# A switch stage that sorts its tokens by expert on the chip

### What is the reference?

```python
def _L1_ffn_ref(x, switch_w, switch_b, w1, b1, w2, b2):
    E, F = (8, 512)
    t = x.reshape(-1, d)
    logits = t @ switch_w + switch_b
    route_prob = jax.nn.softmax(logits, axis=-1)
    route_prob_max = jnp.max(route_prob, axis=-1)
    routes = jnp.argmax(route_prob, axis=-1)
    out = jnp.zeros_like(t)
    for e in range(n_experts):
        h = jax.nn.gelu(t @ w1[e] + b1[e])
        y = h @ w2[e] + b2[e]
        mask = (routes == e)[:, None]
        out = jnp.where(mask, y, out)
    out = out * route_prob_max[:, None]
...
x = x + jnp.tanh(g_ffn[1]) * _L1_ffn_ref(_layernorm(x, axis=-1), ...)
```

### What does the change do?

Class `Switch` takes the place of `Experts(self, "f1")`. All 32 tiles are normalised and routed first. With matrix products by tables of ones the kernel counts the tokens of each expert and gives every token a slot, such that each expert's tokens begin at a multiple of 128; 39 tiles of 128 slots always suffice. GpSimd scatters the normalised rows with 32 indirect DMAs (128 rows of 512 bytes each) to a buffer in memory that was cleared at the start of the kernel; SyncE reads it back in four chunks. Each of the 39 tiles then runs with the weights of one expert, found by an index that TensorE and VectorE load in a register; products are in fp32 with the tokens as the stationary side. The results go to memory in four chunks, 32 indirect DMAs gather them in the tokens' order, and VectorE adds them to X.

```diff
+SLOT_TILES = TILES + E1 - 1
...
+class Switch:
+    CHUNK = 10
...
+    def tensor(self, pe):
...
+        def turn(j):
+            i = j // self.CHUNK
+            if j % self.CHUNK == 0:
+                pe.wait_ge(s[f"sorted{i}"], past[f"sorted{i}"] + 16)
+            at_least(pe, s["xT"], j - 1, past["xT"])
+            pe.transpose(k.bank[j % 2][:, 0:P], self.sorted(j), ident).then_inc(s["xTp"], 1)
+
+        def up(j, e):
+            pe.wait_ge(s["xT"], past["xT"] + j + 1)
+            at_least(pe, s["biased"], j - 1, past["biased"])
+            pe.matmul(k.bank[2 + j % 2][:, :], self.at(f"xT{j % 2}"), up_w[:, bass.ds(e * F1, F1)],
+                      start=True, stop=True).then_inc(s["up"], 1)
+
+        def turn_hidden(j):
+            pe.wait_ge(s["hid"], past["hid"] + j + 1)
+            at_least(pe, s["hidT"], j - 1, past["hidT"])
+            for f in range(F1 // P):
+                last = pe.transpose(k.bank[4 + j % 2][:, f * P:(f + 1) * P],
+                                    self.at(f"hid{j % 2}")[:, f * P:(f + 1) * P], ident)
+            last.then_inc(s["pT"], 1)
+
+        def down(j, e):
+            pe.wait_ge(s["hidT"], past["hidT"] + j + 1)
+            at_least(pe, s["Y"], j - 1, past["Y"])
+            for f in range(F1 // P):
+                last = pe.matmul(k.bank[6 + j % 2][:, 0:P], self.at(f"hidT{j % 2}")[:, f * P:(f + 1) * P],
+                                 down_w[:, bass.ds(e * F1 + f * P, P)], start=(f == 0), stop=(f == F1 // P - 1))
+            last.then_inc(s["y"], 1)
...
+        places()
+        pe.wait_ge(k.loaded["f1"], 16 * k.loads["f1"])
+        pe.wait_ge(s["owner"], past["owner"] + 1)
+        owner = {}
+        for j in range(SLOT_TILES + 3):
+            if j < SLOT_TILES:
+                owner[j] = pe.value_load(self.owner(j), min_val=0, max_val=E1 - 1)
+                turn(j)
+            if 1 <= j <= SLOT_TILES:
+                up(j - 1, owner[j - 1])
+            if 2 <= j <= SLOT_TILES + 1:
+                turn_hidden(j - 2)
+            if j >= 3:
+                down(j - 3, owner[j - 3])
...
+    def scalar(self, act):
...
+        for j in range(SLOT_TILES + 2):
+            if j < SLOT_TILES:
+                turned(j)
+            if j >= 2:
+                turned_hidden(j - 2)
+            if 1 <= j <= SLOT_TILES:
+                gelu(j - 1)
...
+    def vector(self, dve):
...
+        def bias(j):
+            e = dve.value_load(self.owner(j), min_val=0, max_val=E1 - 1)
+            dve.wait_ge(s["up"], past["up"] + j + 1)
+            at_least(dve, s["hid"], j - 1, past["hid"])
+            dve.tensor_tensor(self.at(f"pre{j % 2}"), k.bank[2 + j % 2][:, :], self.at("b1")[:, bass.ds(e * F1, F1)],
+                              ALU.add).then_inc(s["biased"], 1)
+            return e
...
+        stats(0)
+        for g in range(GROUPS):
+            if g < GROUPS - 1:
+                stats(g + 1)
+            normalise(g)
+        choose()
+        slots()
...
+        for j in range(SLOT_TILES + 2):
+            if j < SLOT_TILES:
+                owner[j] = bias(j)
+            if j >= 2:
+                keep(j - 2, owner[j - 2])
+        for t in range(TILES):
+            add(t)
...
+    def gpsimd(self, pool):
...
+        pool.wait_ge(k.s_cleared, 16 * len(self.chunks()))
+        pool.wait_ge(s["slots"], past["slots"] + 1)
+        for t in range(TILES):
+            pool.indirect_dma_start(k.sorted_dram, bass.IndirectOffsetOnAxis(slot[:, t:t + 1], 0), self.rows(t), None)\
+                .then_inc(s["sent"], 16)
+        pool.wait_ge(s["sent"], past["sent"] + 16 * TILES)
+        pool.wait_ge(s["stored"], past["stored"] + 16 * len(self.chunks()))
+        for t in range(TILES):
+            pool.indirect_dma_start(self.rows(t), None, k.results_dram, bass.IndirectOffsetOnAxis(slot[:, t:t + 1], 0))\
+                .then_inc(s[f"back{t // 8}"], 16)
+
+    def sync(self, sp):
...
+        sp.wait_ge(s["sent"], past["sent"] + 16 * TILES)
+        for i, (a, b) in enumerate(self.chunks()):
+            sp.dma_start(self.at("sorted")[:, a * D:b * D].rearrange("p (j d) -> p j d", d=D),
+                         k.sorted_dram[a * P:b * P, :].rearrange("(j p) d -> p j d", p=P)).then_inc(s[f"sorted{i}"], 16)
+        for a, b in self.chunks():
+            sp.wait_ge(s["Y"], past["Y"] + b)
+            sp.dma_start(k.results_dram[a * P:b * P, :].rearrange("(j p) d -> p j d", p=P),
+                         self.at("sorted")[:, a * D:b * D].rearrange("p (j d) -> p j d", d=D)).then_inc(s["stored"], 16)
...
-                        Experts(self, "f1"), WholeAttention(self), Choices(self), Attention(self, "x3"), Mixture(self)]
+                        Switch(self), WholeAttention(self), Choices(self), Attention(self, "x3"), Mixture(self)]
...
         if n == 0:
+            empty = self.X[:, TILES:TILES + 1, :]
+            sp.wait_ge(self.s_prepared, 2)
+            for a, b in self.program[4].chunks():
+                sp.dma_start(self.sorted_dram[a * P:b * P, :].rearrange("(j p) d -> p j d", p=P),
+                             empty.broadcast_to([P, b - a, D])).then_inc(self.s_cleared, 16)
```

More of the change, by code:

```diff
@@ L59, in __init__, with within @@
             self.width += n
+    def within(self, name, widths):
+        start = self.at[name][0]
+        for inner, n in widths:
+            self.at[inner] = (start, start + n)
+            start += n
     def __call__(self, tile, name):
@@ L1329, in sync, with expert_constants @@
         pass
+def expert_constants():
+    c = np.zeros((P, SORT_W.width), np.float32)
+    row = np.arange(P)
+    SORT_W(c, "before")[:] = row[:, None] < row[None]
+    tile, expert = np.arange(TILES * E1) // E1, np.arange(TILES * E1) % E1
+    for half in range(2):
+        own_tile, own = half * (P // E1) + row // E1, row % E1
+        SORT_W(c, f"earlier{half}")[:] = (own[:, None] == expert[None]) & (own_tile[:, None] < tile[None])
+    SORT_W(c, "same")[:] = (row % E1)[:, None] == np.arange(E1)[None]
+    SORT_W(c, "first")[:] = E1 - np.arange(E1)[None]
+    SORT_W(c, "start")[:] = np.arange(SLOT_TILES + 1)[None] * P
+    SORT_W(c, "ones")[:] = 1.0
+    return c
@@ new lines, with __init__, chunks, at @@
+class Switch:
+    CHUNK = 10
+    def __init__(self, k):
+        self.k = k
+        n = SLOT_TILES
+        self.s, self.past = k.signals(
+            {"stats": GROUPS, "rstd": GROUPS, "xn": GROUPS, "lnT": GROUPS, "hT": GROUPS, "logits": GROUPS, "e": 1, "exp": 1,
+             "chosen": 1, "counts": 1, "kept": 1, "places": 1, "slots": 1, "owner": 1, "sent": 16 * TILES,
+             "xT": n, "xTp": n, "up": n, "biased": n, "hid": n, "pT": n, "hidT": n, "y": n, "Y": n,
+             "tables": 32, "stored": 16 * len(self.chunks())}
+            | {f"sorted{i}": 16 for i in range(len(self.chunks()))} | {f"back{i}": 8 * 16 for i in range(4)})
+        self.gate = ATT_W(k.att_w, "switch")
+        self.logits_at = k.bank[2][:, 0:TILES * E1]
+    def chunks(self):
+        return [(a, min(a + self.CHUNK, SLOT_TILES)) for a in range(0, SLOT_TILES, self.CHUNK)]
+    def at(self, name):
+        return SW_BUF(self.k.work, name)
+    def by_tile(self, name):
+        return self.at(name).rearrange("p (t e) -> p t e", t=TILES)
+    def tensor(self, pe):
+        k, s, past = self.k, self.s, self.past
+        ident = CONST(k.const, "ident")
+        up_w, down_w = k.arena_b[:, 0:E1 * F1], k.arena_b[:, E1 * F1:2 * E1 * F1]
+        def turn_tokens(n):
+            pe.wait_ge(s["xn"], past["xn"] + n + 1)
+            at_least(pe, s["hT"], n - 1, past["hT"])
+            for c in range(TPG):
+                last = pe.transpose(k.bank[n % 2][:, c * P:(c + 1) * P], self.rows(n * TPG + c), ident)
+            last.then_inc(s["lnT"], 1)
+        def logits(n):
+            pe.wait_ge(s["hT"], past["hT"] + n + 1)
+            for c in range(TPG):
+                at = (n * TPG + c) * E1
+                last = pe.matmul(self.logits_at[:, at:at + E1], k.hT[n % 2][:, c * P:(c + 1) * P], self.gate,
+                                 start=True, stop=True)
+            last.then_inc(s["logits"], 1)
+        def places():
+            mark = self.at("mark")
+            pe.wait_ge(s["tables"], past["tables"] + 32)
+            pe.wait_ge(s["chosen"], past["chosen"] + 1)
+            for half in range(2):
+                last = pe.matmul(k.bank[3][:, half * P:(half + 1) * P], mark[:, half * P:(half + 1) * P],
+                                 self.table("ones"), start=True, stop=True)
+            last.then_inc(s["counts"], 1)
+            pe.wait_ge(s["kept"], past["kept"] + 1)
+            counts = [self.at("counts")[:, half * P:(half + 1) * P] for half in range(2)]
+            n = TILES * E1
+            pe.matmul(k.bank[4][:, 0:n], self.table("before"), mark, start=True, stop=False)
+            pe.matmul(k.bank[4][:, 0:n], counts[0], self.table("earlier0"), start=False, stop=False)
```

(185 more changed lines are left out.)

### What does the profiler show before the change?

How to read it: one execution, slowest core, us unless ns; L and a number is a source line. 1 busy time by engine, 2 the same in 40 slices (tenths; PEclk the granted TensorE clock), 3 DMA queues, 4 the chain that set the end, 5 groups by cost and what they waited for, 6 DMA issues and landing times.

```text
span 2502.4 us, 50843 instructions
## 1 busy us (share of the span) xinstructions
PE 2166.2 (87%) x17050; PEld 1677.5 (67%) x17050; DVE 1654.9 (66%) x4529; ACT 1089.1 (44%) x1867; POOL 461.7 (18%) x743
## 2 busy tenths in 40 slices
PE   6886688779999899799999986777898599999998
PEld 3454344568888556699999963444465588888888
DVE  6996788877777688533222246777887766666664
ACT  3654356522333377344444432222575243344443
POOL 3432344200000244000000002433453000000000
PEclk9998899989999999899999997978899699999999
DMA  2010000000000003000000011000000000000000
GB/s 82 14 68 1 1 1 0 1 1 1 0 0 0 15 17 138 1 1 0 0 0 0 0 39 30 1 0 0 22 13 1 1 1 1 1 1 1 1 0 35
DMA packets 7124, 30.55 MB, mean 12 GB/s; under 512 B 840, under 2 KB 848, under 8 KB 5840
## 3 DMA queue, kind: packets, MB, share of 16 engines
q1 hardware_dynamic: 6992, 28.96, 3.3%
HBM read 26.86 MB, written 2.10 MB: 12 GB/s over the span
## 4 chain that ended last, share of the span: by engine, by line
PE 57%; DVE 21%; issue 11%; DVEq 7%; ACT 2%; POOL 2%; DMA 1%; POOLq 0%; ACTq 0%; SPq 0%
PE psum L1205 13%; PE psum L117 6%; PE psum L119 6%; PE psum L118 6%; PE psum L183 5%; PE psum L1610 4%; DVE top L444 3%; PE psum L208 2%; PE psum L196 2%; PE psum L1599 2%; DVEq L457 2%; DVE psum L441 2%; DVE work L1691 2%; DVEq L442 1%; PE psum L245 1%
## 5 line engine op out<-in xcount | busy, mean ns | idle before, releaser
L628 POOL TENSOR_TENSOR rstd<-veps,minus_half 128x4 f32<-128x4 f32 x78 | 78.9, 1011 | 1473.4 <-DVE veps L621 1183.4
L1274 DVE SCALAR_TENSOR_TENSOR X<-psum,work,X 128x128 f32 (+1 forms) x512 | 144.8, 344 | 309.8 <-PE psum L1205 303.4
L183 PE MATMUL psum<-work 128*64 128x512 f32 x1024 | 256.6, 625 | 40.4 <-DVE work L494 27.6
L582 POOL TENSOR_SCALAR work<-work,const,zero 128x256 f32<-128x256 f32 x488 | 278.4, 584 | 0.2 <-issue 0.2
L1205 PEld LDWEIGHTS psum<-arena_b,work 128*128 128x128 f32 x2048 | 238.3, 192 | 4.9
L1205 PE MATMUL psum<-arena_b,work 128*128 128x128 f32 x2048 | 238.7, 275 | 0.0
L1247 ACT ACTIVATE work<-psum,arena_b 128x512 f32<-128x512 f32 x256 | 169.6, 688 | 152.7 <-PE psum L119 150.9
L117 PE MATMUL psum<-HThigh,f_high 128*128 (+1 forms) x512 | 216.4, 423 | 20.6 <-DVE work L1296 17.5
L1650 ACT ACTIVATE work<-psum 128x384 f32<-128x384 f32 (+1 forms) x192 | 102.6, 535 | 278.7 <-PE psum L119 278.7
L119 PE MATMUL psum<-HThigh,w_low 128*128 (+1 forms) x512 | 203.7, 398 | 0.0
L118 PE MATMUL psum<-HTlow,f_high 128*128 (+1 forms) x512 | 203.7, 398 | 0.0
(11 more groups left out here) (250 smaller groups left out, 4127.7 us busy)
## 6 DMA issues: line engine op xcount, KB each, us to landing
work<-ctx_t_dram SPq DMA_DIRECT2D x32, 256.0 KB, 2.9
arena_b<-f_w_dram SPq DMA_DIRECT2D x2, 2056.0 KB
arena_a<-f_w_dram SPq DMA_DIRECT2D x2, 2016.0 KB, 18.3
arena_a<-f_w_dram SPq DMA_DIRECT2D x2, 1536.0 KB, 8.3
X<-x_dram SPq DMA_DIRECT2D x1, 2048.0 KB, 12.7
work<-ctx_n_dram SPq DMA_DIRECT2D x8, 256.0 KB, 3.8
out_dram<-X SPq DMA_DIRECT2D x1, 2048.0 KB, 6.3
att_w<-att_w_dram SPq DMA_DIRECT2D x1, 1342.5 KB, 7.2
```

The lines of the kernel that those rows point to most:

```text
L183: last = pe.matmul(k.bank[2 * (c % 2) + n][b * S:(b + 1) * S, :], k.QT[gp][:, at:at + S], k.Kblk[c // 2][:, 2 * (c % 2) + b, n * 8:(n + 1) ...
L582: last = pool.tensor_scalar(k.Kblk[half][:, :, h, :], src, CONST(k.const, "head")[:, h:h + 1], k.zero[:, 0:1], ALU.mult, ALU.add)
```

### How fast was the old version?

| what | us |
|---|---|
| time, median of 3 runs | 2506.07 (2504.26 to 2509.34) |
| span of the profiled execution | 2502.4 |
| TensorE busy | 2166.2 (87%) |
| VectorE busy | 1654.9 (66%) |
| ScalarE busy | 1089.1 (44%) |
| GpSimd busy | 461.7 (18%) |
| first and last start of the gelu of f1, L1247 | 1041.1 and 1466.4 |

### What was expected?

The switch stage was taken as bound by TensorE; 43 + 51 + 140 + 51 = 285 us would replace 440, 155 us less, nothing changing outside. Forecast 2350 us, between 2310 and 2420.

### Faster or slower?

Change in run time: -8.8%.

The changed kernel takes 2284.97 us (median of 4 runs, 2282.77 to 2288.58) against 2505.16 us for the kernel before (4 runs, 2503.66 to 2509.34): ratio 0.9121, 95% interval 0.9108 to 0.9134.

The account below looks back on a forecast made before the run.

Parts of the forecast that it names:

- four pieces: New switch stage: routing, scatter with read-back, 39 tiles, and last store with gather run one after the other, 285 us.
- stage before: Old switch stage: TensorE computes all eight experts for every token, about 440 us with its first group.
- routing: Start of the new stage: all tokens at once, VectorE setting the pace, then some 25 small dependent operations, 43 us.
- scatter and read-back: After routing: 32 indirect scatters from GpSimd, 42 us, plus 9 us until the first 640 KB chunk is back.
- 39 tiles, filling and draining: Loop over sorted tiles: 3.4 us each, 133 us, and 7 us of filling and draining.
- last store, gather, additions: End of the new stage: last store, 32 indirect gathers and last additions, 4 + 42 + 5 us.
- the stages ahead and behind: Kernel outside the switch stage: nothing should change; the new clearing store lies early, under the first attention.
- the price of a tile: One turn of the tile loop: 3.4 us, with TensorE's 2.75 us plus register loads and waits.
- register loads and waits: Tile loop: added to TensorE's 2.75 us a tile to reach 3.4 us.
- 2.75 us of matrix work: TensorE per tile: five transposes, one 512-column fp32 product (1.02 us) and four 128-column products (0.91 us).
- each indirect DMA of 128 rows: Scatter and gather: 1.3 us of GpSimd each, estimated from a small GpSimd operation at 1.01 us.
- strongest way to the other side: Scatter and gather: over 4 us per indirect DMA, 64 taking 260 us, kernel about 2530 us; slower given 0.06.

### Why was the prediction right in its direction and too small?

The main cause of the measured outcome: the switch stage no longer computes all eight experts for every token, but 39 pairs of one tile and one expert in place of 256. TensorE is busy 118.6 us in the stage in place of 435.0, and the stage takes 228.6 us in place of 445.2, which is 216.6 us of the 221.9 between the two profiled spans. The price for it is 95.7 us in which the tokens are sorted through memory and brought back and TensorE idles; with scatter, gather and their transfers left out, the stage took 142.9 us.

The gain doesn't come from the other form of the products. With the first product of the old stage alone turned into plain fp32, all experts kept, the old stage took 39.9 us more. A pair of one tile and one expert costs more in the new form, 2.30 us on the path against 428 / 256 = 1.67 us before, where that still holds the routing of the next tokens.

The forecast was 2350 us, between 2310 and 2420: a new stage of 285 us, added up from four pieces one after the other, in place of 440, and nothing gained elsewhere, so 155 us less. Term by term (us):

| term | forecast | measured |
|---|---|---|
| stage before | 440 | 445.2 |
| routing | 43 | 38.5 |
| scatter and read-back | 51 | 46.3 |
| 39 tiles, filling and draining | 140 | 94.4 |
| last store, gather, additions | 51 | 49.3 |
| stage after | 285 | 228.6 |
| the stages ahead and behind | 0 | 5.3 less |

The step that failed is the price of a tile: 3.4 us were taken, 2.30 us is what a turn takes. That is 43 of the 46 us in its row, and that row is 46 of the 67 us that were missed between the profiled spans (221.9 less 155). It failed in two places.

- For register loads and waits 0.65 us a turn had been added without a row for it, 25 us in all. They cost nothing. With constant experts in place of the loaded ones the loop took 94.7 us, with the loads 94.4. A turn is TensorE's work without a gap (83.00 of 83.00 us busy from 1120 to 1203), and this holds in a longer run: with each tile taken twice the stage grew by 90.7 us for 39 turns, 2.33 us each.
- The 2.75 us of matrix work is 2.30, which is the other 18 us. The forecast added durations that the timeline shows, 1.02 us for the first product and 0.65 for four transposes, and these run on into the next instruction's. In the chain of waits, where each is counted until the next takes over, the first product is 0.86 and the five transposes 0.55 us, where 0.81 had been put. The second product, whose price had been taken from a long unbroken run (7.30 us for 64 instructions, so 0.91 for eight), takes 0.89: over many instructions the overlap hardly counts. The Trainium skill (Perfetto Trace Analysis, section "Summary: the profiler window per engine type") says that the profile gives TensorE's instructions an estimated end. The rows agree: the first product's 1.02 us from 1125.01 end after the next transposes have begun, at 1125.87.

Routing was put at 43 us and took 38.5, but that closeness is luck. The forecast had VectorE set the pace, with some 21 us for the statistics and normalising of eight groups and 22 us for the small operations behind them. Measured are 26.0 and 12.5 us, two errors that cancel. In the first part TensorE holds the chain for 19.3 us, with 2.50 us of transposes and logits for each group at the lower level of its clock (granted 0.50); the forecast had no term for TensorE there.

What was right: the old stage was bound by TensorE, and the gain is the 217 of its 256 pairs of tile and expert that are no longer computed. Also, each indirect DMA of 128 rows was put at 1.3 us, and it takes 1.26. This last hit was luck too: the only support was the 1.01 us of a small GpSimd operation of another kind. The strongest way to the other side was an indirect DMA of over 4 us, by which the kernel would have ended at about 2530 us, slower than before; that needed more than three times the measured price. With 64 rows each the price fell only to 1.20 us, so between 64 and 128 rows it is paid by instruction and hardly by row. The four pieces (routing, scatter and read-back, tiles, gather and additions) do stand one after the other; with the sorting left out the stage shrank by 85.7 us, the two stretches' 95.7 less the additions and signals that came back.

The remaining 5.3 us outside the stage are not explained by a run. 2.0 of them lie before the stage begins, where kernels with the same stages ahead differ by up to 3.2 us; 2.9 lie in the last attention and the mixture (743.2 against 740.3 us). VectorE's five pauses of nearly 3 us in the loop of the mixture, without which a variant of the changed kernel took 17 us less, are in both kernels and no part of the difference.

### What carries over to other kernels?

Where tokens choose one expert of eight and the matrix engine is full, sorting can pay even at fp32 prices and through memory: here 39 tile turns and 96 us of moving replaced 256 tile turns. A loop bound by TensorE is priced by the distance from one instruction to the next in the chain of waits, not by the sum of the rows' durations, and side work (a register load, a copy, a bias) is added only where the chain goes through it. When a variant's total moves by an amount that its own stage doesn't show, compare stage by stage before believing a mechanism; here the total of the constant-expert variant spoke for a cost of register loads that doesn't exist.

### What did the runs show of the hardware that I had not expected?

Adding 234 memsets to VectorE's program, in a stretch where it waits, made the kernel 17 us faster (2267.59 against 2284.97 us). The loop of the last stage, which isn't touched, lost a pause of 2.7 to 3.0 us in each of five turns, and the packets on the instruction queue q14 over these turns fell from 31 to 6. Five pauses are some 14 us; the end part as a whole was 16 us shorter (740.3 to 724.0 us). By the counts of q14, kernels with 70 packets have the pauses (before, changed, without sorting, DMAs of 64 rows) and those with 44 to 50 don't (constant experts, each tile twice, the memsets, plain fp32 in the old stage). Which lengths give the pauses wasn't tried.

An indirect DMA that scatters 128 rows of 512 bytes takes GpSimd 0.96 us plus a gap of 0.30, one that gathers them 0.94 plus 0.30, and one of half the rows 0.90 plus 0.30.

TensorE's granted clock was 1.00 in the attention ahead of the stage (1014 to 1027 us) and 0.50, the lower level (1.2 GHz), in the routing from 1034.2 to 1053.6 us, while TensorE was busy 19.27 of 19.40 us there. Before that, from 1027.0 to 1034.2, it had been busy only 1.08 us. It is at 0.50 through the scatter too, and the loop's first two 512-column products take 1.88 and 1.62 us in the chain, against 0.86 at the full clock (2.4 GHz); the third takes 1.03, the next 0.89 and 0.86. For clock, filling and draining together the loop loses 4.7 us (94.4 less 39 x 2.30). The 46 us of idling in the scatter are not to blame for that: without the sorting TensorE stands still for 5.17 us ahead of the loop, and still the first two products take 1.76 and 1.71 us and the loop 94.4 us (1070.12 to VectorE's last result at 1164.51).
